# Context rows scaled in place by GpSimd after round one, and slot squares summed between the query's high and low products

**Profile.** How to read it: one execution, slowest core, us unless ns; L and a number is a source line. 1 busy time by engine, 2 the same in 40 slices (tenths; PEclk the granted TensorE clock), 3 DMA queues, 4 the chain that set the end, 5 groups by cost and what they waited for, 6 DMA issues and landing times.

```text
span 126.1 us, 3237 instructions; the slowest of 8 cores (123.1 to 126.1 us)
## 1 busy us (share of the span) xinstructions
PE 110.7 (88%) x1299; PEld 70.7 (56%) x1299; DVE 73.6 (58%) x256; ACT 56.0 (44%) x177; POOL 20.7 (16%) x31
## 2 busy tenths in 40 slices
PE   6987947999989669896998999949799999999992
PEld 2455826569949556595754693417283424555571
DVE  5289695965765933669465239998815584223300
ACT  4006999862736971369930234360620124222220
POOL 4043086100003057020571000000001000000000
PEclk9999995899999999999999999999999999999999
DMA  1999999989999996000005999997000000000000
GB/s 46 217 279 273 338 331 370 327 236 373 321 320 353 317 317 246 21 5 0 5 0 172 321 266 298 286 329 307 31 0 0 5 0 0 0 0 0 8 0 21
DMA packets 4927, 21.24 MB, mean 168 GB/s; under 512 B 942, under 2 KB 1457, under 8 KB 3505
## 3 DMA queue, kind: packets, MB, share of 16 engines
q1 hardware_dynamic: 4767, 20.78, 51.3%
q10 hardware_dynamic: 146, 0.26, 0.6%
HBM read 20.97 MB, written 0.07 MB: 167 GB/s over the span
## 4 chain that ended last, share of the span: by engine, by line
PE 48%; issue 26%; DVE 20%; ACT 3%; POOL 1%; POOLq 0%; DVEq 0%
PE bank L970 11%; PE bank L987 6%; PE bank L630 6%; PE bank L789 6%; PE bank L637 6%; PE bank L676 5%; PE bank L978 2%; PE bank L757 2%; DVE e L1114 2%; DVE mx L1120 2%; DVE arena L1236 1%; DVE e L1161 1%; PE bank L719 1%; POOL ln_r L350 1%; DVE mix L1222 1%
## 5 line engine op out<-in xcount | busy, mean ns | idle before, releaser
L637 PE MATMUL bank<-idle 128*128 128x512 f16 x104 | 27.9, 404 | 3.4 <-DVE arena L1386 1.7
L637 PEld LDWEIGHTS bank<-idle 128*128 128x128 f16 x104 | 10.0, 106 | 15.2 <-issue 3.9
L472 ACT ACTIVATE e<-e,shift,rinv 128x64 f32<-128x64 f32 x31 | 13.2, 428 | 1.0 <-DVE shift L1127 1.0
L789 PE MATMUL bank<-arena,e 128*64 128x129 f32 x156 | 10.0, 276 | 3.3 <-DVE e L1161 2.2
L630 PE MATMUL bank<-q,arena 128*128 128x64 f16 x234 | 8.8, 199 | 2.7 <-DVE arena L1236 2.6
L789 PEld LDWEIGHTS bank<-arena,e 128*64 128x64 f32 x156 | 8.5, 136 | 4.6 <-DVE e L1161 3.0
L357 POOL TENSOR_TENSOR aqk<-aqk 128x1024 f16<-128x1024 f32 x4 | 8.4, 2133 | 11.7 <-ACT aqk L464 5.9
L630 PEld LDWEIGHTS bank<-q,arena 128*128 128x128 f16 x234 | 8.0, 102 | 3.5 <-DVE arena L1236 3.1
L614 ACT ACTIVATE arena<-bank 128x256 f32<-128x256 f32 x8 | 3.1, 384 | 15.4 <-PE bank L970 15.4
L1461 DVE SCALAR_TENSOR_TENSOR arena<-arena,bank 128x256 f32<-128x256 f32 x8 | 3.4, 419 | 10.7 <-ACT arena L614 10.7
L350 POOL TENSOR_TENSOR ln_r<-ln_var,minus_half 128x1 f32<-128x1 f32 x3 | 1.7, 554 | 35.2 <-DVE ln_var L1029 35.2
(11 more groups left out here) (201 smaller groups left out, 216.9 us busy)
## 6 DMA issues: line engine op xcount, KB each, us to landing
gu_early<-in_gu SPq DMA_DIRECT2D x4, 1024.0 KB, 23.4
aqk<-in_aqk SPq DMA_DIRECT2D x1, 2048.0 KB, 18.3
dn_early<-in_dn SPq DMA_DIRECT2D x4, 512.0 KB, 24.3
aqk<-in_gu SPq DMA_DIRECT2D x2, 1024.0 KB, 10.3
arena<-in_gu SPq DMA_DIRECT2D x2, 1024.0 KB, 12.9
arena<-in_ctx_main SPq DMA_DIRECT2D x3, 516.0 KB, 8.2
av<-in_av SPq DMA_DIRECT2D x1, 1024.0 KB, 20.8
wo<-in_wo SPq DMA_DIRECT2D x1, 1024.0 KB, 21.7
```

The costliest lines, as they stand in the source:

```text
L472: ins = act.activation(e32[:, t], e32[:, t], ACT.Exp, scale=rinv[:, t:t + 1], bias=shift[:, t:t + 1], accum_out=sm[:, t:t + 1])
L637: pe.matmul(bank[:, b, :], idle16[:, 0:P], idle16[:], start=True, stop=True)
L789: last = pe.matmul(U[c * N:(c + 1) * N], e32[:, t], X[:, t, c], start=(t == 0), stop=(t == MT - 1))
```

**Starting point.**

- time, median of 2 runs: 128.6 us (127.86 to 129.35)
- the profiled execution's own time: 127.89 us
- its span (slowest core; the cores 123.1 to 126.1): 126.1 us
- PE, DVE, ACT, POOL busy in the span: 88%, 58%, 44%, 16%
- round two / round three (new state to new state): 36.2 to 51.8 / 51.8 to about 66 us

**Computes.**

```python
def rmsnorm(x, w, eps=EPS):
    return x * jax.lax.rsqrt(jnp.mean(x * x, axis=-1, keepdims=True) + eps) * w
...
Pn = rmsnorm(P, input_norm_w)
k_proj = Pn @ Wk.T
v_proj = Pn @ Wv.T
for _ in range(NUM_ITERS):
    sn = rmsnorm(slots, slot_norm_w)
    q_proj = sn @ Wq.T
    scores = jnp.einsum('bkd,bmd->bkm', q_proj, k_proj) * SCALE
    attn = jax.nn.softmax(scores, axis=-2)
    attn = attn / (jnp.sum(attn, axis=-1, keepdims=True) + EPS)
    updates = jnp.einsum('bkm,bmd->bkd', attn, v_proj)
    slots = gru_cell(updates, slots, gru_wih, gru_whh, gru_bih, gru_bhh)
```

**Patch.** After the update of round one GpSimd multiplies the context rows (and the extra column) in place by `rinv`: three groups at once, the fourth after round two's `row_table`. In rounds two and three the `weigh` step is gone and `attend` multiplies by the inverted sum itself; round two's update waits for the scaled rows of its group. In the same rounds the squares of the slots stand between the query's high and low products on TensorE. The new semaphore `rows_scaled` is declared beside the others.

```diff
@@ -382,10 +382,21 @@
                 pool.tensor_tensor(rr[:], rinv[:, t0:t1].unsqueeze(2).broadcast_to([P, t1 - t0, N]),
                                    rb[:].unsqueeze(1).broadcast_to([P, t1 - t0, N]), ALU.mult).then_inc(rr_done, 1)
 
+            def scale_rows(g):
+
+                t0, t1 = groups[g]
+                rows = X[:, t0:t1].rearrange("p t c n -> p t (c n)")
+                pool.wait_ge(U_full, 1)
+                pool.tensor_tensor(rows, rows, rinv[:, t0:t1].unsqueeze(2).broadcast_to([P, t1 - t0, ROW]),
+                                   ALU.mult).then_inc(rows_scaled, 1)
+
             for s in range(ITERS):
                 if s == 0:
                     pool.wait_ge(in_X[0], 16)
                     square_pair(0, ST)
+                elif s == 1:
+                    for g in range(3):
+                        scale_rows(g)
                 pool.wait_ge(ms_read, s + 1)
                 pool.tensor_tensor(hr[0:N], hms[0:N], minus_half[0:N, 0:1], ALU.pow).then_inc(hr_ready, 1)
                 if s == 0:
@@ -397,6 +408,8 @@
                     row_norms(2)
                 else:
                     row_table(s)
+                    if s == 1:
+                        scale_rows(3)
 
                     pool.wait_ge(a_done, 4 * s + 4)
                     for k in range((s - 1) * C, s * C):
@@ -784,6 +797,8 @@
                     if s == 0:
                         pe.wait_ge(rms_done, (1, 1, 2, 2)[k])
                         pe.wait_ge(tail_clear, 2)
+                    elif s == 1:
+                        pe.wait_ge(rows_scaled, k + 1)
                     for t in range(t0, t1):
                         for c in range(C):
                             last = pe.matmul(U[c * N:(c + 1) * N], e32[:, t], X[:, t, c], start=(t == 0),
@@ -802,9 +817,9 @@
                     state_squares(s)
                     turn_context(1)
                 query(s, HIGH, h16_hi)
-                query(s, LOW, h16_lo)
                 if s:
                     state_squares(s)
+                query(s, LOW, h16_lo)
                 if s == 0:
                     spread_scale(s)
                     turn_context(2)
@@ -1150,15 +1165,20 @@
                     dve.wait_ge(summed, s)
                 dve.reciprocal(sm[:, t0:t1], sm[:, t0:t1]).then_inc(inverted, 1)
 
-            def weigh(s, g):
+            def weigh(g):
                 t0, t1 = groups[g]
-                dve.wait_ge(inverted, 4 * s + g + 1)
+                dve.wait_ge(inverted, g + 1)
                 dve.tensor_tensor(rw[:, t0:t1], sm[:, t0:t1], rinv[:, t0:t1], ALU.mult).then_inc(weighed, 1)
 
             def attend(s, g):
                 t0, t1 = groups[g]
-                dve.wait_ge(weighed, 4 * s + g + 1)
-                dve.tensor_tensor(e32[:, t0:t1], e32[:, t0:t1], bc(rw[:, t0:t1]), ALU.mult).then_inc(a_done, 1)
+                if s == 0:
+                    dve.wait_ge(weighed, g + 1)
+                    weight = rw
+                else:
+                    dve.wait_ge(inverted, 4 * s + g + 1)
+                    weight = sm
+                dve.tensor_tensor(e32[:, t0:t1], e32[:, t0:t1], bc(weight[:, t0:t1]), ALU.mult).then_inc(a_done, 1)
 
             def softmax(s):
 
@@ -1171,7 +1191,7 @@
                         if g == 2:
                             row_rms(TA, MR)
                         invert(s, g)
-                        weigh(s, g)
+                        weigh(g)
                         attend(s, g)
                 else:
                     read(s, 0)
@@ -1184,15 +1204,12 @@
                     peak(s, 2)
                     invert(s, 0)
                     shift_of(s, 2)
-                    weigh(s, 0)
                     attend(s, 0)
                     total(s)
                     invert(s, 1)
-                    weigh(s, 1)
                     attend(s, 1)
                     for g in range(2, len(groups)):
                         invert(s, g)
-                        weigh(s, g)
                         attend(s, g)
 
             def take_update(s):
```

More of the change, by code:

```diff
@@ L226, in perceiver_program @@
             A_full A_scaled A_hi A_lo ih_full ih_hi ih_lo hh_hi hh_lo b_lo iw_spread iw_scaled
-            idle_made XT_full XT_hi XT_lo ssq_act sq_done ssq_dve ssq_eps rinv_ready rms_done aw_scaled aw_hi aw_lo
+            rows_scaled idle_made XT_full XT_hi XT_lo ssq_act sq_done ssq_dve ssq_eps rinv_ready rms_done aw_scaled aw_hi aw_lo
             h_ready h16_hi h16_lo hsq_done ms_full ms_read hr_ready rb_full rb_ready
@@ L239, in perceiver_program @@
          A_full, A_scaled, A_hi, A_lo, ih_full, ih_hi, ih_lo, hh_hi, hh_lo, b_lo, iw_spread, iw_scaled,
-         idle_made, XT_full, XT_hi, XT_lo, ssq_act, sq_done, ssq_dve, ssq_eps, rinv_ready, rms_done, aw_scaled, aw_hi, aw_lo,
+         rows_scaled, idle_made, XT_full, XT_hi, XT_lo, ssq_act, sq_done, ssq_dve, ssq_eps, rinv_ready, rms_done, aw_scaled, aw_hi, aw_lo,
          h_ready, h16_hi, h16_lo, hsq_done, ms_full, ms_read, hr_ready, rb_full, rb_ready,
```

**Effect.** The kernel now needs 2.5% more time.

| | before | after |
|---|---|---|
| time, median | 127.98 us (10 runs, 127.68 to 131.31) | 131.32 us (11 runs, 131.03 to 131.48) |
| spans of the 8 cores | 123.1 to 126.1 us | 125.9 to 129.3 us |
| GpSimd busy, share of the span | 16% | 22% |

The ratio is 1.0248, with a 95% interval of 1.0218 to 1.0278: slower by 2.5%, about 3.3 us. In some executions four of the eight cores run for a while at a lower clock whatever the kernel, and stages are then read from the other cores.

The account below looks back on a forecast made before the run. One chain through all engines, DMA off it, VectorE and TensorE taking turns, was taken as the bound. Terms -0.4 + 0.6 + 0.9 = +1.1 us; from 128.6 us, the lower run weighing somewhat, 129.4 us, range 127.6 to 131.0.

Parts of the forecast that it names:

- within 2%: Whole kernel: time changes by at most 2% either way, chance 0.86; faster by over 2% 0.03, slower by over 2% 0.11.
- The keep step of round one waits for the third scaling, 0.9 us later state: End of round one: VectorE's keep step waits for GpSimd's third scaling, ending at 36.4 instead of 35.4 us; state 0.9 us later.
- all other VectorE steps keep their times: Beside GpSimd's weights in round three: other VectorE steps seen there keep their times; the keep step takes 0.53 instead of 0.23 us.
- The scalings themselves: After round one's update: GpSimd's first three groups take 2.15, 2.15 and 1.6 us, from 30.5 until about 36.4 us.
- The squares, moved ahead of the query's low products, cost 0.3 us a round: Query of rounds two and three: squares delay it by about 0.3 us, 0.6 us for both; the earlier norm is worth nothing.
- The missing weigh step gives 0.4 us a round: Attends of rounds two and three: two 0.2 us weigh steps leave the path, each update may end 0.4 us sooner, 0.8 both.
- Most of that is lost again in round three, where the keep step waits for GpSimd's weight splitting, which follows ScalarE's exponentials: End of round three: the keep step still waits for GpSimd, which follows the exponentials, so the 0.4 us gain is mostly lost.

**Why the prediction was wrong.**

The time forecast was 129.4 us (127.6 to 131.0), with "within 2%" as the likeliest outcome; the kernel took 131.32 us, 2.5% more than before. The side was right, the size was not.

**The main cause.** The scaling of the context rows on GpSimd makes VectorE wait: a VectorE step with two inputs in SBUF, or the keep step (`tensor_scalar` from SBUF to SBUF), cannot run beside one of these GpSimd instructions, which read SBUF, but waits for its end. Without the scalings the stages from the end of round one's update to the last new state take 34.88 us, with them 37.98 us, before the change 34.71 us: 3.1 of the 3.27 us are theirs, partly through the clock. With the scaling of the third group alone left out, the keep step took 0.21 us instead of 1.50 us, and the first of these stages 1.28 us less: far more than that group's quarter of the work, so it is a wait for one instruction and not a shared rate. The Trainium skill says this of the two-input steps, "SBUF — State Buffer", section "Who interferes with whom": a VectorE instruction with two SBUF inputs contends with a GpSimd instruction that reads SBUF, and the one that comes second is blocked for the whole instruction; the trace agrees, with 1.75 and 0.77 us for such steps of 0.95 and 0.16 us, and with 0.29 us unchanged for steps with an input in PSUM. The keep step has one input only and still took 1.50 us instead of 0.23 us.

**Step by step.**

- *The keep step of round one waits for the third scaling, 0.9 us later state.* Right in kind, half the size, and this is the step that failed: the stage grew by 1.89 us. The prediction had noticed that the keep step alone was long beside GpSimd in round three, and took it that all other VectorE steps keep their times. The others it had seen there all had an input in PSUM. The two weight steps (the low halves of the state weights, 768 elements, both inputs in SBUF) had not stood beside GpSimd's weight splitting, and beside the scalings they do wait, and make GpSimd wait. The scalings themselves were faster than forecast (1.91 us for 1032 elements, not 2.15 us; some 5.2 us for all three by estimate, not 5.9 us), but each weight step got in ahead of one and held GpSimd up by 0.71 us, so that they ended 6.6 us behind their start. The second weight step waited 0.8 us; the keep step then met the third scaling almost at its start and waited 1.27 us. Without the third scaling the keep step took 0.21 us and the stage 6.33 us.
- *Nothing said of the clock.* This was missing. While VectorE waited, TensorE stood still for 2.28 us (0.39 us before the change), and 1.5 to 2.3 us after it had resumed the granted clock fell, on all eight cores; on the slowest it was 0.51 for 3.3 us (1.2 GHz instead of 2.4). With nine more idle matmuls in the gap the clock stayed at 1.00 and the stages took 0.62 us less. The Trainium skill's "TensorE: Matmul & The Clock Gate", section "What's actually happening", has the clock follow how busy TensorE has been; this trace agrees, since with the gap filled and all else equal the fall is gone.
- *Nothing said of the fourth scaling.* This was missing too. It stands right behind `row_table`, and the first shift step (two inputs in SBUF) waited for it: 0.77 us instead of 0.16 us, at the head of ScalarE's exponentials. Without the scalings round two from the new state to the end of the update took 10.07 us; with the first, second and fourth, and the clock up, 10.68 us. The difference is 0.61 us, as long as the wait of that one step.
- *The squares, moved ahead of the query's low products, cost 0.3 us a round.* Right: 0.25 us in each. Before, the sums ran on TensorE while ScalarE read the query; ahead of the low products they hold the query up, and the earlier norm is not used earlier, as its spreading stands behind the first scores in TensorE's program. With the squares put back, round three took 2.61 us from the new state to the spread norm instead of 2.86 us, as before the change.
- *The missing weigh step gives 0.4 us a round.* Right: 0.39 us from the spread norm to the end of round three's update (7.61 to 7.22 us). In round two, without the scalings, the new state to the end of the update took 10.07 us instead of 10.21 us, which is the same gain less the 0.25 us of the squares.
- *Most of that is lost again in round three, where the keep step waits for GpSimd's weight splitting, which follows ScalarE's exponentials.* Right, in amount and in path. The update ended 0.39 us sooner, and the stage behind it grew by 0.39 us. The keep step ended 0.07 us after GpSimd's splitting with the change and 0.08 us after it before, and took 0.52 and 0.53 us where it takes 0.21 to 0.23 us with nothing beside it, so about 0.3 us of it is that wait. A second, shorter path follows the exponentials as well: ScalarE was busy with the projection weights when the turned update (the update transposed on TensorE, ready for the gates) could be read:

```profile
65.34 1.06 ACT L477 ACTIVATE aqk<-aqk 128x1024 f16<-128x1024 f32 x1
...
66.31 0.26 ACT L544 ACTIVATE u<-bank 128x128 f16<-128x128 f32 x1
```

That is the changed kernel's timeline, core 2. Had ScalarE read it sooner, the keep step would have waited longer for GpSimd; had GpSimd ended sooner, the new state would have come some 0.3 us sooner at most, held by ScalarE. No run took either away: this is read from the timelines.

The terms close: +1.89 (round one's tail), +0.61 (fourth scaling), +0.6 (clock), +0.5 (squares), -0.78 (weigh), +0.39 (GpSimd and ScalarE at the end of round three) and +0.08 (keep step of round two) make 3.3 us, against 3.27 us in the stages and 3.3 us in the time. The prediction's own sum was +1.1 us: it was short by 1.0 us on the tail, lacked the clock and the fourth scaling, 1.2 us together, and the small term of round two, 0.1 us, and had 0.1 us too much for the squares.

What stays open: no run moved the two inputs of a waiting VectorE step to PSUM, or let GpSimd only write, so that it is the reading of two SBUF inputs, and not another trait of these steps, rests on the comparison of steps within the traces. The fourth scaling was not left out alone either. And the gap does not decide on the clock by itself: with the third group unscaled and a gap of 1.00 us it fell on two of four cores, and without any scaling it fell in round three on two of four, where it cost 0.8 and 0.95 us. What separates these cores is open.

**What to carry to other kernels.**

Before work is given to an idle GpSimd, list the VectorE steps that will run beside it and mark those with two inputs in SBUF and those like the keep step, one input from SBUF to SBUF (a row maximum by `tensor_reduce` did not wait here: 0.42 us beside the fourth scaling, as before). Each marked one can wait for a whole GpSimd instruction, here up to 1.7 us, and it is the meeting of single instructions that counts, not the share of time GpSimd is busy. A rule drawn from steps seen beside GpSimd holds only for steps of the same kind of operands. And when a chain gets a new gap of 2 us or so on TensorE, look at the granted clock behind it: the price of the gap can be paid a second time, here 0.6 us on top of 1.9.

**What the runs showed of the hardware that was not expected.**

- A VectorE step of four elements a partition took 0.77 us instead of 0.16 us beside a scaling of 1.05 us: the length of the wait has nothing to do with the step's own size.
- GpSimd waits as well: where VectorE's step of 0.95 us got in between two scalings, the later one was 0.71 us longer (2.62 us instead of 1.91 us). Three scalings in a row took 5.92 us where one step got in, and 6.63 us where two did.
- The granted clock did not fall in the gap of 2.28 us but 1.5 to 2.3 us after TensorE had resumed, and came back about 3.4 us later.
